# Two narrow attentions on halves of TensorE's rows, and a rotary projection by the order of its weight's columns

## The chip, the cores and the metric

One core of a Trainium2 chip runs the whole program. The time is that of the device for one execution, in microseconds (us); the figure to compare is the median of several. A profile of one more execution gives every instruction's start and length. TensorE is PE in it (its weight loads PEld), VectorE is DVE, ScalarE is ACT, GpSimd is POOL, and SyncE is SP, which issues the DMA transfers.

## What is computed

Four layers follow each other on x of shape (4, 1024, 256), each x = x + attention(xn) * silu(ffn(xn)), with xn the layernorm of x. The change touches the attentions of layers 1 and 2, both with 16 heads of 16 features and a causal mask. Layer 1:

```python
qkv = x @ w_qkv
q, k, v = jnp.split(qkv, 3, axis=-1)
...
q = _apply_rope(q, cos, sin)
k = _apply_rope(k, cos, sin)
scores = jnp.einsum('bhqd,bhkd->bhqk', q, k) * scale
...
scores = jnp.where(causal, scores, jnp.finfo(scores.dtype).min)
attn = jax.nn.softmax(scores, axis=-1)
out = jnp.einsum('bhqk,bhkd->bhqd', attn, v)
```

`_apply_rope` joins x1 * cos - x2 * sin and x2 * cos + x1 * sin, x1 and x2 being the two halves of a head's features. Layer 2 is the same without it. The inputs are float32.

## The kernel before

The program is a row of stages, each with its own tiles and semaphores and a barrier behind it. Layer 1 has the update and layernorm n1, the projection p1, the attention a1, then its other half; layer 2 has n2, p2, a2 and so on. Tile names in the profile leave out the stage's number: p_ stands for p0, p1, p2 or p3, and a_ for any attention.

`project_stage` (p0, p1, p2) works through 8 chunks of 512 tokens. Per chunk TensorE makes four tiles of queries and keys, each of six matmuls (line 416: two halves of the contraction, three products of a high and a low fp32r part), and the values (line 427). p1 also rotates: line 406 multiplies the copied tile by a permutation, GpSimd multiplies by the cosine (line 545), VectorE by the sine (514) and adds (518). Then each tile is cut into three bf16 parts, high, middle and low, by turns of ScalarE (458, 462) and VectorE (521, 524), and stored to q_parts and k_parts. SyncE loads x two chunks ahead, before it issues a chunk's stores. `rotary_project_stage` (p3 only) has its weight's columns so ordered that the two features of a rotation stand in two tiles of a pair at the same row. It needs no permutation: VectorE multiplies both by cosine and sine (722, 724), GpSimd adds (754). It loads the next x at the head of a chunk (609), behind the last chunk's stores (625, 628), and VectorE cuts that x (710) as the first thing of the chunk.

`narrow_attention_stage` (a1, a2) has 16 units, each of four heads of one batch, all 1024 positions. The six products of three parts lie as 6 x 16 = 96 rows under each other, so that one bf16 matmul of 96 rows gives a head's scores. A unit's scores are made twice. Once as pieces of one block of 128 queries by up to 512 keys (line 1263, mask 1265) into SC, of which VectorE takes row maxima (1406); 38 pieces. The maxima are negated, cut into parts (1411 and on), transposed, sent through memory and put into three more rows of the queries. Then transposed, keys by queries, as steps (1289, mask 1292) into ST, now less the maximum, and ScalarE takes exponentials from there (1379); 22 of them, up to 1024 wide. The value matmuls (1304) use 32 columns of the array per head, four heads beside each other, and add up in OT; a column of ones gives the sums. OT is copied (1387), transposed (1278) and divided (1427, 1429).

TensorE runs in the order written here: the steps of a unit mixed with its values and with the pieces of the next two units, by a table (PIECES_AT, LEAD). Four units are one turn of a loop with three turns; the last four stand behind it. Queries and keys of four units are held, and loaded four units ahead.

## Time and profile before

| | us |
|---|---|
| median of 3 runs | 4457.68 (4455.02 to 4460.19) |
| the profiled execution, its time | 4460.05 |
| its span, at a mean granted TensorE clock of 0.895 | 4458.3 |
| TensorE busy | 3545.9 (80%) |
| VectorE busy | 2136.7 (48%) |
| ScalarE busy | 1639.5 (37%) |
| GpSimd busy | 535.6 (12%) |

The program is long and its stages differ, so these shares say little about any of them; the windows further down do. p1 runs from 695 to 851 us of the span, a1 from 856 to 1457, p2 from 1880 to 1971, a2 from 1976 to 2580, p3 from 3097 to 3357. A granted clock of 1.00 is 2.4 GHz, one of 0.50 is 1.2.

### The profile page before, as it was taken

Reading aid. Unit: us, or ns where it says so; the run is one execution under the profiler, and the core shown is the slowest. Engines: PE = TensorE matmul, PEld = TensorE weight load, DVE = VectorE, ACT = ScalarE, POOL = GpSimd, SP = SyncE. Lnnn points to the kernel's source line nnn. Section 1 sums busy time; section 2 is a strip of 40 time slices with the busy share of each in tenths; the row PEclk is TensorE's granted clock in tenths of the full one; section 3 lists DMA queues with packets and bytes.
Section 4 is the critical chain, followed back from the end, with each engine's and each line's share of the span. In section 5 each row is a group of like instructions: output and inputs, shape, how many; then the busy total and the mean of one; then the engine's idle time right before and its main releaser. Section 6 shows DMA issues by size and latency. Waiting matters only on the chain. (4 is left out here: it accounts for less than half of the span.)

```text
span 4458.3 us, 66098 instructions
## 1 busy us (share of the span) xinstructions
PE 3545.9 (80%) x22056; PEld 2529.3 (57%) x22056; DVE 2136.7 (48%) x4019; ACT 1639.5 (37%) x2727; POOL 535.6 (12%) x334
## 2 busy tenths in 40 slices
PE   5798965699999555579999947936777999998978
PEld 4686854334444443453444434625666888887867
DVE  3233236677776550457777600025444666663201
ACT  3323323345556221254555601112104445443321
POOL 0011212300000000010000030020441111111310
PEclk9899977789999776788999958977888999999999
DMA  5321145644441214784444243346553222222045
GB/s 187 112 76 51 38 167 184 142 61 59 60 61 31 68 34 125 250 211 61 63 62 60 33 148 111 118 144 213 147 156 103 82 71 73 82 63 68 29 135 148
DMA packets 458304, 455.40 MB, mean 102 GB/s; under 512 B 103518, under 2 KB 377505, under 8 KB 456753
## 3 DMA queue, kind: packets, MB, share of 16 engines
q1 hardware_dynamic: 455024, 444.85, 38.8%
q0 software_dynamic: 3072, 7.83, 0.5%
q8 instruction: 126, 2.06, 0.2%
q14 instruction: 82, 0.66, 0.1%
HBM read 265.65 MB, written 187.48 MB: 102 GB/s over the span
## 5 line engine op out<-in xcount | busy, mean ns | idle before, releaser
L1406 DVE TENSOR_REDUCE a_pm<-a_SC 128x1 f32<-128x512 f32 (+3 forms) x1216 | 767.9, 660 | 261.1 <-PE a_SC L1265 147.8
L1379 ACT ACTIVATE a_pT<-a_ST 128x1024 f32<-128x1024 f32 (+3 forms) x704 | 583.2, 867 | 483.8 <-PE a_ST L1289 285.1
L1263 PE MATMUL a_SC<-a_ks,a_qs 96*128 96x512 bf16 (+3 forms) x1536 | 488.1, 348 | 87.6 <-DMA a_maskT<-in_maskT 51.5
L1289 PE MATMUL a_ST<-a_qs,a_ks 99*128 99x512 bf16 (+3 forms) x1536 | 419.2, 333 | 14.4 <-ACT a_pT L1379 7.9
L902 PE MATMUL a_O<-a_v,a_pT 128*128 128x128 f32 (+1 forms) x2816 | 415.5, 294 | 0.0
L945 ACT ACTIVATE a_prob<-a_SC,a_nmax 128x1024 f32<-128x1024 f32 (+7 forms) x288 | 225.7, 784 | 495.0 <-DVE a_nmax L987 463.8
L1263 PEld LDWEIGHTS a_SC<-a_ks,a_qs 96*128 96x128 bf16 x1536 | 150.1, 100 | 415.9 <-DVE a_pm L1406 262.6
L902 PEld LDWEIGHTS a_O<-a_v,a_pT 128*128 128x128 f32 x2816 | 373.3, 192 | 11.6
L876 PE MATMUL a_SC<-a_kp,a_qp 128*128 128x512 f32 (+2 forms) x1344 | 348.4, 391 | 29.6 <-DVE a_kp L1020 23.3
L1304 PE MATMUL a_OT<-a_pT,a_vp 128*32 128x512 f32 (+3 forms) x3072 | 327.3, 498 | 0.0
L987 DVE TENSOR_REDUCE a_nmax<-a_SC 128x1 f32<-128x1024 f32 (+7 forms) x288 | 232.3, 807 | 153.1 <-PE a_SC L879 80.6
L876 PEld LDWEIGHTS a_SC<-a_kp,a_qp 128*128 128x128 f32 x1344 | 234.2, 192 | 66.1 <-issue 33.5
L1289 PEld LDWEIGHTS a_ST<-a_qs,a_ks 99*128 99x128 bf16 x1536 | 150.5, 99 | 169.5 <-ACT a_pT L1379 50.5
L892 PE MATMUL a_T<-a_ident,a_prob 128*128 128x128 f32 x1408 | 205.5, 276 | 39.9 <-ACT a_prob L945 39.1
L218 PE MATMUL n_S<-n_wo,n_oT 128*128 128x256 f32 x768 | 192.9, 414 | 25.6 <-ACT n_oT L243 25.6
L1292 PE MATMUL a_ST<-a_maskT,a_identb 128*128 128x128 bf16 x1024 | 212.0, 221 | 0.0
L416 PE MATMUL p_Q<-p_x,p_w 128*128 128x512 f32 x576 | 162.2, 435 | 61.0 <-DVE p_w L528 49.1
L1265 PE MATMUL a_SC<-a_mask,a_identb 128*128 128x128 bf16 x1024 | 210.5, 230 | 0.0
L656 PE MATMUL p_Q<-p_x,p_w 128*128 128x512 f32 x576 | 148.6, 421 | 65.5 <-DVE p_ts L724 52.7
L1618 DVE TENSOR_TENSOR f_h<-f_U,f_sg 128x512 f32<-128x512 f32 x96 | 66.3, 690 | 270.0 <-ACT f_sg L1585 270.0
L218 PEld LDWEIGHTS n_S<-n_wo,n_oT 128*128 128x128 f32 x768 | 158.7, 210 | 56.6 <-ACT n_oT L243 26.1
L1034 POOL TENSOR_TENSOR a_qp<-a_q,a_qp 128x1024 fp32r<-128x1024 f32 (+1 forms) x33 | 84.9, 2571 | 822.9 <-ACT a_qp L939 822.9
(229 smaller groups left out, 5415.0 us busy)
## 6 DMA issues: line engine op xcount, KB each, us to landing
a_qs<-q_parts SPq DMA_DIRECT2D x192, 128.0 KB, 6.9
a_ks<-k_parts SPq DMA_DIRECT2D x192, 128.0 KB, 7.3
q<-p_fin SPq DMA_DIRECT2D x80, 256.0 KB, 3.2
xnT<-n_xnT SPq DMA_DIRECT2D x32, 512.0 KB, 2.8
p_xT<-xnT SPq DMA_DIRECT2D x32, 512.0 KB, 5.2
n_g<-g SPq DMA_DIRECT2D x32, 512.0 KB, 6.8
r_w<-in_re_w SPq DMA_DIRECT2D x16, 1024.0 KB, 8.6
a_q<-q SPq DMA_DIRECT2D x32, 512.0 KB, 4.3
```

The lines of the kernel that those rows point to most:

```text
L218: last = pe.matmul(SP_[t // 2][:, t % 2, :], oT[:, t * o_chunks + c, :], wo[:, c, :], start=(c == 0), stop=(c == o_chunks - 1))
L876: last = pe.matmul(SC[k][:, lo:hi], q[:, u, h, c, qb * P:(qb + 1) * P], key[:, u, c, lo:hi], start=term == terms[0], stop=term == terms[-1 ...
L902: last = pe.matmul(O[k][:], pT[:, k, b, :], vt[:, u, b, :], start=(b == 0), stop=(b == nb[s] - 1))
L945: act.activation(prob[:, k, 0:nb[s] * P], SC[k][:, 0:nb[s] * P], ACT.Exp, bias=nmax[:, k:k + 1], accum_out=rsum[:, s % 4:s % 4 + 1]).then_ ...
L987: dve.tensor_reduce(nmax[:, k:k + 1], SC[k][:, 0:nb[s] * P], AX, ALU.max, negate=True).then_inc(m_ready, 1)
L1263: last = pe.matmul(bank, qs[0:KR, u, j, qb * P:(qb + 1) * P], ks[0:KR, u, j, lo:hi], start=True, stop=not diag)
L1265: last = pe.matmul(bank[:, w - P:w], identb[:], mask[:], start=False, stop=True)
L1289: last = pe.matmul(src[:, j - j0, lo:hi], ks[0:KR + NR, u, j, kb * P:(kb + 1) * P], qs[0:KR + NR, u, j, kb * P + lo:kb * P + hi], start=Tr ...
L1292: last = pe.matmul(src[:, j - j0, 0:P], identb[:], maskT[:], start=False, stop=True)
L1304: last = pe.matmul(OT[32 * j:32 * j + 32, lo:hi], vp[:, u % 2, kb, j, :], pT[:, kb % 2, j, lo - kb * P:hi - kb * P], start=(kb == 0), stop ...
L1379: act.activation(dst, src, ACT.Exp).then_inc(e_ready, 1)
L1406: dve.tensor_reduce(pm[:, j:j + nh, qb, lo // 512:lo // 512 + 1], src, AX, ALU.max).then_inc(sc_used, 1)
```

## The change

In the attentions, queries and keys are kept as two fp32r parts (high and low) in place of three bf16 parts. Three products of 16 rows are 48 rows; with two rows for the maximum and zeros they fill 64, so that two heads lie on the two halves of the 128 rows, and one matmul is issued for each half. The masks are matmuls of 64 rows too, in two halves (`identh`, `maskh`, `maskTh`), 128 and 64 columns wide, so that scores and masks all use halves. SC has two buffers of two banks, and a maximum covers both halves: 20 pieces. Steps are ordered by the half of the queries, then by block of keys: 12 steps, each at most 512 wide, with 40 exponentials in all, over three banks of ST. OT is a single bank, copied twice per unit. The maxima go from `mt` to the rows of the queries without a trip through memory. The loop is written out for its first four units too.

p1 becomes a `rotary_project_stage` with one pair of tiles for q and one for k, cut into two parts, ScalarE making the high one and VectorE the low. p2 stays a `project_stage` and makes two parts.

```diff
--- before.py
+++ after.py
@@ -327,8 +327,7 @@
             ts = st.sb("ts", [P, 2, CH])
             RP = [st.ps(f"R{k}") for k in range(2)]
         if parts:
-            part = st.sb("part", [P, FS, 3, CH], BF16)
-            rest = st.sb("rest", [P, FS, CH])
+            part = st.sb("part", [P, FS, 2, CH], F32R)
         if rope or not parts:
             fin = st.sb("fin", [P, FS, CH])
...
+                        sp.dma_start(qk_out(i, u, j), part[:, j].bitcast(F32) if parts else fin[:, j % 2]).then_inc(tile_stored[j % 2], 16)
                     sp.wait_ge(v_copied, (n + 1) * VS + 2)
                     for lo, hi, dst in v_out(i, u):
                         sp.dma_start(dst, vs[:, u, lo:hi, :].rearrange("p t (c n) -> p t c n", n=P)).then_inc(v_stored[u], 16)
...
-                    def mid(j):
-                        act.wait_ge(r1_ready, n * J + j + 1)
-                        act.copy(part[:, j, 1, :], rest[:, j]).then_inc(mid_ready, 1)
...
-                            dve.tensor_tensor(rest[:, j - 1], fin[:, j - 1], part[:, j - 1, 0, :], ALU.subtract).then_inc(r1_ready, 1)
-                        if parts and j >= 2:
-                            dve.wait_ge(mid_ready, m - 2 + 1)
-                            dve.tensor_tensor(part[:, j - 2, 2, :], rest[:, j - 2], part[:, j - 2, 1, :], ALU.subtract).then_inc(tile_ready, 1)
+                            dve.tensor_tensor(part[:, j - 1, 1, :], fin[:, j - 1], part[:, j - 1, 0, :], ALU.subtract).then_inc(tile_ready, 1)
...
-PART_PAIRS = [(0, 0), (0, 1), (0, 2), (1, 0), (1, 1), (2, 0)]
+PART_PAIRS = [(0, 0), (0, 1), (1, 0)]
 HG, DH = 4, 16
+RT = 2
...
 KR = len(PART_PAIRS) * DH
-NR = 3
-PIECES_AT = [3, 7, 6, 6, 4, 4, 4, 4]
-LEAD = 14
-VALUES_AT = 0.6
-EARLY = 2
...
+NR = 2
+LEAD = 10
+MAXIMA_AFTER = 2
+HALF = 512
...
         pieces = []
...
+            for lo in range(0, (qb + 1) * P, HALF):
+                hi = min((qb + 1) * P, lo + HALF)
+                if HS * (hi - lo) <= HALF:
+                    pieces.append((qb, lo, hi, list(range(HS))))
+                else:
+                    pieces += [(qb, lo, hi, [s]) for s in range(HS)]
...
         steps = []
...
+        for h in range(2):
+            for kb in range(4 * h + 4):
+                lo = max(kb * P, h * HALF)
+                w = (h + 1) * HALF - lo
+                slots = [list(range(HS))] if HS * w <= HALF else [[s] for s in range(HS)]
+                steps.append((h, kb, lo, w, [(t, ss) for ss in slots for t in range(RT)]))
...
+        stream = [("piece", 1, LEAD + k) for k in range(NP - LEAD)]
+        stream += [("piece", 2, k) for k in range(MAXIMA_AFTER)] + [("maxima", 1, 0)]
+        stream += [("piece", 2, k) for k in range(MAXIMA_AFTER, LEAD)]
+        total = sum(piece_cost(p) for _, _, p in stream)
+        ends = [sum(step_cost((x + 1) % NS) for x in range(s + 1)) for s in range(NS)]
+        shared, seen = [[] for _ in range(NS)], 0
+        for e in stream:
+            at = next(s for s in range(NS) if ends[s] * total > seen * ends[-1])
+            shared[at].append(e)
+            if e[0] == "piece":
+                seen += piece_cost(e[2])
+        shared[1].insert(0, ("out", -1, 1))
+        shared[6].insert(0, ("out", 0, 0))
...
+        def loop(eng, body):
+            body(0, True, True)
+            with eng.Fori(1, units // NU - 1) as i:
+                body(i, False, True)
+            body(units // NU - 1, False, False)
...
+                for t in range(RT):
+                    for r, (a, b) in enumerate(PART_PAIRS):
...
+                            sp.dma_start(dst[at:at + DH, u].bitcast(F32),
+                                         src[part, bass.ds(n * (HG * DH), HG * DH), :].rearrange("(s t r) q -> t r s q", t=RT, r=DH)[t])\
+                              .then_inc(qk_loaded[u], 16)
+                    sp.dma_start(qs[t * RH + KR:(t + 1) * RH, u].bitcast(F32), zeros[:].bitcast(F32)).then_inc(qk_loaded[u], 16)
...
             def piece(i, u, p, q):
...
+                w, on_diag = hi - lo, hi == (qb + 1) * P
+                for x, s in enumerate(ss):
+                    for t in range(RT):
+                        rows = slice(t * RH, (t + 1) * RH)
+                        last = pe.matmul(bank_of(q)[:, t, x * w:(x + 1) * w], qs[rows, u, s, qb * P:(qb + 1) * P], ks[rows, u, s, lo:hi],
+                                         start=True, stop=not on_diag)
+                    if on_diag:
+                        for half in range(2):
+                            for t in range(RT):
+                                rows = slice(t * RH, (t + 1) * RH)
+                                last = pe.matmul(bank_of(q)[:, t, (x + 1) * w - P + half * RH:(x + 1) * w], identh[rows, half, :],
+                                                 maskh[rows, half, half * RH:P], start=False, stop=half == 1)
                 last.then_inc(sc_ready, 1)
...
+            def scores(i, u, s, pair):
+                h, kb, lo, w, uses = steps[s]
+                mine = [(u * UB + ubase[s] + k, *uses[k]) for k in range(pair * RT, (pair + 1) * RT)]
+                for m, _, _ in mine:
+                    pe.wait_ge(e_ready, i * NE_ + (former(m) + 1 + HELD))
+                for x in range(len(mine[0][2])):
+                    for m, t, ss in mine:
+                        rows = slice(t * RH, (t + 1) * RH)
+                        last = pe.matmul(ST[m % len(ST)][:, x * w:(x + 1) * w], ks[rows, u, ss[x], kb * P:(kb + 1) * P],
+                                         qs[rows, u, ss[x], lo:lo + w], start=True, stop=not diag[s])
+                        if x == len(ss) - 1 and not diag[s]:
+                            last.then_inc(st_ready, 1)
+                    if diag[s]:
+                        for half in (1, 0):
+                            for m, t, ss in mine:
+                                rows = slice(t * RH, (t + 1) * RH)
+                                last = pe.matmul(ST[m % len(ST)][:, x * w:x * w + (half + 1) * RH], identh[rows, half, :],
+                                                 maskTh[rows, half, 0:(half + 1) * RH], start=False, stop=half == 0)
+                                if x == len(ss) - 1 and half == 0:
+                                    last.then_inc(st_ready, 1)
+
...
+            def body(i, first, more):
+                for u in range(NU):
+                    n, n_ahead = i * NU + u, followers(u, more)
...
+                    for s in range(NS):
+                        if s + 1 < NS:
+                            nxt = (i, u, s + 1)
+                        else:
+                            nxt = (*ahead_of(i, u, 1), 0) if n_ahead else None
+                        pairs = [("scores", k) for k in range(len(steps[nxt[2]][4]) // RT)] if nxt else []
+                        work = pairs[:1] + [("values", 0)] + pairs[1:]
+                        mine = events(s, n_ahead, before(u, first))
+                        if nxt and nxt[2] == 0:
+                            first_step(nxt[0], nxt[1])
+                        for k, (kind, x) in enumerate(work):
+                            if kind == "values":
+                                values(i, u, s)
...
+                                scores(*nxt, x)
+                            for what, a, p in mine[len(mine) * k // len(work):len(mine) * (k + 1) // len(work)]:
+                                if what == "piece":
+                                    piece(*ahead_of(i, u, a), p, q)
+                                elif what == "maxima":
+                                    maxima_transpose(n + 1, q)
+                                else:
+                                    out_transpose(n + a, p, q)
+                                q = q + 1
...
+            def exps(i, u, s):
                 n = i * NU + u
-                seen = START + n * PU - skipped(u, more)
-                for kb in range(QB):
-                    act.wait_ge(av_ready, n * QB + kb + 1)
-                    for t in range(done[kb], done[kb + 1]):
-                        src, dst = st_view(t)
-                        act.wait_ge(st_ready, n * NT + t + 1)
-                        act.activation(dst, src, ACT.Exp).then_inc(e_ready, 1)
-                    if kb == 5:
-                        copy(n, 0, seen)
-                copy(n, 1, seen)
-
-            def copy(n, h, seen):
-                act.wait_ge(av_ready, n * QB + 4 * (h + 1) + 2)
-                act.wait_ge(sc_ready, seen - 1 + h)
-                act.copy(osb[:, h], OT[:, h * 512:(h + 1) * 512]).then_inc(ot_copied, 1)
-
-            def body(i, more):
+                act.wait_ge(av_ready, n * NS + s + 1 - NBUF + AHEAD)
+                for k, (t, ss) in enumerate(steps[s][4]):
+                    m = u * UB + ubase[s] + k
+                    src, dst = st_view(m, s, t, ss)
+                    act.wait_ge(st_ready, i * NE_ + m + 1)
+                    act.activation(dst, src, ACT.Exp).then_inc(e_ready, 1)
...
-    project_stage(nc, "p1", a, xnT, a["w1"], KC, KC, D, 0.25, qk_parts, token_major(vn),
-                  rope=(a["perm16"], a["cos16"], a["sin16"]), parts=True)
-    narrow_attention_stage(nc, "a1", a, q_parts, k_parts, vn, on, m_rows, B * 4)
+
+    def qk1(n, j, x):
+        i, u = divmod(n, 2)
+        dst = q_parts if j == 0 else k_parts
+        return [dst[k, i * D:(i + 1) * D, u * CH:(u + 1) * CH].rearrange("(h x r) t -> x h r t", x=2, r=DH // 2)[x] for k in range(2)]
+    rotary_project_stage(nc, "p1", a, xnT, a["w1"], 1, 1, D, 0.25, qk1, token_major(vn), (a["cos16"], a["sin16"]), parts=2)
+    narrow_attention_stage(nc, "a1", a, q_parts, k_parts, vn, on, B * 4)
     slots, slot_out = scratch("slots", (B, ES, D)), scratch("slot_out", (B, ES, D))
```

TensorE, in the steady part of a1 before: behind the values of a block (a_OT) stand pieces for the maxima (a_SC) and steps (a_ST), one matmul per head, each with its mask.

```order
L1304 MATMUL a_OT<-a_pT,a_vp 32x512 x4
L1259 REGISTER_ALU
L1263 MATMUL a_SC<-a_ks,a_qs 128x256
L1265 MATMUL a_SC<-a_mask,a_identb 128x128
L1263 MATMUL a_SC<-a_ks,a_qs 128x256
L1265 MATMUL a_SC<-a_mask,a_identb 128x128
L1284 REGISTER_ALU
L1289 MATMUL a_ST<-a_qs,a_ks 128x384
L1292 MATMUL a_ST<-a_maskT,a_identb 128x128
L1289 MATMUL a_ST<-a_qs,a_ks 128x384
L1292 MATMUL a_ST<-a_maskT,a_identb 128x128
L1259 REGISTER_ALU
```

After, the same engine between two value groups of a unit's second half; x2 is a pair of halves.

```order
L1340 MATMUL a_OT<-a_pT,a_vp 32x512 x4
L1288 MATMUL a_SC<-a_ks,a_qs 128x512 x2
L1318 MATMUL a_ST<-a_qs,a_ks 128x512 x2
L1288 MATMUL a_SC<-a_ks,a_qs 128x512 x2
L1318 MATMUL a_ST<-a_qs,a_ks 128x512 x2
L1340 MATMUL a_OT<-a_pT,a_vp 32x512 x4
L1288 MATMUL a_SC<-a_ks,a_qs 128x512 x2
L1294 MATMUL a_SC<-a_maskh,a_identh 128x128 x2
L1294 MATMUL a_SC<-a_maskh,a_identh 128x64 x2
L1318 MATMUL a_ST<-a_qs,a_ks 128x512 x2
L1288 MATMUL a_SC<-a_ks,a_qs 128x512 x2
L1294 MATMUL a_SC<-a_maskh,a_identh 128x128 x2
```

Two pieces and one and a half steps that stood in eight and more instructions are now pairs, and the second pair of a step (a_ST) stands behind the values and a piece of the first.

SyncE in p1 before, in the loop: the last stores of a chunk (p_part, then the values), and the load that follows them, which fetches x for the chunk after the next.

```order
L383 DMA q_parts<-p_part 128x3x512
L382 REGISTER_ALU
L383 DMA k_parts<-p_part 128x3x512
L382 REGISTER_ALU
L383 DMA k_parts<-p_part 128x3x512
L384 ISA
L386 ISA
L386 DMA vn<-p_v 128x4x256
L379 REGISTER_ALU
L372 ISA
L372 DMA p_xT<-xnT 128x2x512
```

After, a whole chunk of p1, from one load to the next.

```order
L598 DMA p_xT<-xnT 128x2x512
L610 DMA q_parts<-p_part 16x8x512 x4
L610 DMA k_parts<-p_part 16x8x512 x4
L617 DMA vn<-p_v 128x4x256
L598 DMA p_xT<-xnT 128x2x512
```

A chunk has eight stores of q and k in place of four. The load at its head now fetches x for the very next chunk, which VectorE cuts first of all, and it stands behind all stores of the chunk before.

## Rows read from the trace of the kernel before

**Rows 1.** Windows: busy PE, PEld, DVE, ACT, POOL; clock; DMA share; GB/s.
```profile
695.00:855.00 160.00, 112.23 (x448) 78.58 (x448) 109.68 (x137) 72.33 (x121) 44.72 (x32) 0.85 0.43 143
907.00:1440.00 533.00, 504.78 (x4001) 222.83 (x4001) 391.82 (x713) 298.73 (x371) 8.59 (x14) 0.98 0.40 53
1895.00:1965.00 70.00, 65.92 (x353) 55.49 (x352) 44.26 (x63) 59.66 (x109) 0.00 (x0) 0.98 0.75 247
3096.00:3357.00 261.00, 193.51 (x960) 164.18 (x960) 126.44 (x108) 31.36 (x44) 114.28 (x48) 0.87 0.57 156
```

**Rows 2.** Line 1411 in two stretches: duration, first and last start.
```profile
L1411 DVE TENSOR_REDUCE a_nm<-a_pm x4: 219/220/221, 1078.0 to 1180.3; 128x32 f32<-128x64 f32 x4
...
L1411 DVE TENSOR_REDUCE a_nm<-a_pm x7: 219/220/221, 1005.4 to 1219.2; 128x32 f32<-128x64 f32 x7
```

**Rows 3.** Timeline of a1, four places: start, length, engine, line, tiles.
```profile
1056.44 0.39 PE L1263 MATMUL a_SC<-a_ks,a_qs 96*128 96x512 bf16 x1 [3.36 <-issue]
...
1205.41 1.07 PE L1304 MATMUL a_OT<-a_pT,a_vp 128*32 128x512 f32 x8
1206.41 0.60 PE L1263 MATMUL a_SC<-a_ks,a_qs 96*128 96x512 bf16 x2
...
1207.13 0.27 PE L1289 MATMUL a_ST<-a_qs,a_ks 99*128 99x256 bf16 x1
1207.44 1.77 ACT L1379 ACTIVATE a_pT<-a_ST 128x768 f32<-128x768 f32 x2 [1.32 <-PE a_ST L1289]
...
1217.60 0.42 PE L1304 MATMUL a_OT<-a_pT,a_vp 128*32 128x128 f32 x8
1217.96 0.39 PE L1263 MATMUL a_SC<-a_ks,a_qs 96*128 96x512 bf16 x1
...
1431.68 5.39 ACT L1379 ACTIVATE a_pT<-a_ST 128x1024 f32<-128x1024 f32 x6 [0.51 <-PE a_ST L1289]
1432.76 0.39 PE L1289 MATMUL a_ST<-a_qs,a_ks 99*128 99x512 bf16 x1 [0.24 <-ACT a_pT L1379]
```

**Rows 4.** Timeline of fp32r matmuls, lines 416 and 1560, at full clock.
```profile
72.78 4.50 PE L416 MATMUL p_Q<-p_x,p_w 128*128 128x512 f32 x19
...
598.83 7.36 PE L1560 MATMUL f_D<-f_wd,f_h 128*128 128x256 f32 x60
```

**Rows 5.** Groups of instructions by line and form: busy, mean ns of one.
```profile
L902 PEld LDWEIGHTS a_O<-a_v,a_pT 128*128 128x128 f32 x2816 | 373.3, 192 | 11.6
L1263 PEld LDWEIGHTS a_SC<-a_ks,a_qs 96*128 96x128 bf16 x1536 | 150.1, 100 | 415.9 <-DVE a_pm L1406 262.6 <-DMA a_maskT<-in_maskT 51.9 <-issue 45.3
L1379 ACT ACTIVATE a_pT<-a_ST 128x1024 f32<-128x1024 f32 x224 | 222.7, 1024 | 240.7 <-PE a_ST L1289 130.8 <-PE a_ST L1292 108.1
L1379 ACT ACTIVATE a_pT<-a_ST 128x512 f32<-128x512 f32 x32 | 19.1, 597 | 44.5 <-PE a_ST L1292 44.5
L1406 DVE TENSOR_REDUCE a_pm<-a_SC 128x1 f32<-128x512 f32 x768 | 503.0, 687 | 136.2 <-PE a_SC L1263 80.0 <-PE a_SC L1265 38.5 <-DVE a_on L1429 5.4
L987 DVE TENSOR_REDUCE a_nmax<-a_SC 128x1 f32<-128x1024 f32 x64 | 78.4, 1225 | 98.3 <-PE a_SC L876 70.4 <-PE a_SC L879 27.9
```

**Rows 6.** Timeline of one chunk's end in the last rotary projection.
```profile
3169.72 3.69 SPq L628 DMA_DIRECT2D v<-p_v  x4
3173.46 0.87 SPq L609 DMA_DIRECT2D p_xT<-xnT  x1
3178.81 1.04 ACT L681 CAST p_x<-p_xT 128x1024 fp32r<-128x1024 f32 x1 [11.96 <-DMA p_xT<-xnT]
3179.89 1.23 DVE L710 TENSOR_TENSOR p_x<-p_xT,p_x 128x1024 fp32r<-128x1024 f32 x1 [15.52 <-ACT p_x L681]
```

**Rows 7.** Lines 625 and 609, that projection's stores and loads: min/median/max ns.
```profile
L625 SPq DMA_DIRECT2D q<-p_fin x64: 595/607/709, 3120.0 to 3346.7; - x64
...
L609 SPq DMA_DIRECT2D p_xT<-xnT x8: 463/834/881, 3097.2 to 3303.6; - x8
...
DMA to landing us min/median/max: 4.8/5.3/12.3
```

449 lines of the change are left out of this document (208 added, 241 removed).

## The prediction

> **What bounds the kernel now.** I read the page's head, then windows over the stages, then the rhythm of the narrow attention and the lengths of its parts, and last the chain of a rotary projection that has the new form already.
>
> The profiled execution has a span of 4458.3 us and a time of 4460.05 us, 2.4 us over the median of 4457.68 us; the sum below is made against 4460. The change touches four stages: the projections p1 and p2 (156 and 90 us), and the narrow attentions a1 and a2 (some 602 us each, 32 units in all). In the steady part of a1 TensorE is busy 504.8 of 533 us at a clock of 0.98, VectorE 391.8, ScalarE 298.7 [rows 1]: TensorE bounds it. The maximum that is taken once per unit gives the period: three periods from 1078.0 to 1180.3 us [rows 2], 34.1 us each. Where the loop jumps back, TensorE stands for another 3.4 us and waits for nothing that the profile shows [rows 3]. In p2 TensorE is busy 65.9 of 70 us, with the DMA engines at a share of 0.75 [rows 1]. Its 353 matmuls there are 7.35 chunks of 48, so a chunk takes 9.5 us.
>
> **The attention, part by part.** A value group of four heads and 512 columns occupies TensorE for 1.00 us until the next matmul starts, one of 128 columns for 0.36 [rows 3]: 0.213 us per 128 columns and 0.145 fixed. In 12 groups with 36 such blocks that is 9.4 us per unit, and the change leaves them as they are. What changes is the scores: 96 matmuls with 96 or 99 bf16 rows become 48 pairs, the two heads of a pair on rows 0-63 and 64-127. One fp32r matmul of 512 columns costs (4.50 - 0.39) / 18 = 0.228 us, one of 256 columns (7.36 - 0.28) / 59 = 0.12 us [rows 4], a column per cycle, as bf16 does (two of 512 and 0.60 us in all, the first then 0.22 ahead of the second [rows 3]). That two halves of the rows work at once no row shows; the nearest is the value group, eight matmuls of 32 columns of the array within 1.07 us [rows 3], so columns do. From both sides: a pair costs one matmul or two. I take one: 0.23, 0.17, 0.12, 0.06 us for 512, 384, 256, 128 columns. A unit has 4 x (6 x 0.23 + 2 x (0.17 + 0.12 + 0.06)) = 8.3 us of pairs, 32 double masks of 192 columns at 0.09 us (2.9), 9.4 of values, and 1.5 of transposes: 22 us of TensorE where there were 34.
>
> VectorE has 20 maxima for 38: 14 of 1024 elements at 1.225 us, 2 of 512 at 0.69 [rows 5] and 4 of 768 between (0.95), 22.3 us, and 2.6 us more around them: 25 us. ScalarE has 40 exponentials for 22: 28 of 512 elements at 0.60 us [rows 5], 8 of 384 (0.49), 4 of 256 (0.38), and two copies of 0.6: 23.4 us, of which neighbours overlap (six of 1.02 us in 5.39 us [rows 3, 5], so 0.15 each), some 19 us. No sum is above 25. But the sums aren't the period: with three score banks, one output bank, and everything on TensorE in order, the new order is a chain.
>
> I walk it. The last exponential of a 512-column step ends at 0. TensorE starts 0.06 later (1431.68 + 1.02, then 1432.76 [rows 3]); its values take 1.00, the maxima piece queued behind them 0.23, then comes the next step's second pair. ScalarE starts on that after 0.39 (the matmul's length) and 0.04 (1207.40 to 1207.44 [rows 3]) and does two exponentials in 1.05. Together 2.8 us. By the built order and the same prices the steps of a unit are: the first 3.3 (a copy of the output, 0.6, ahead of its values), the next three, narrow ones 4.75 together, then 3.4 (a copy again), 2.9, 3.8 (output transposes and two pieces in the chain), 3.5 (a piece waits for VectorE), 2.8, and the last three 5.2: 29.6 us. To this 0.1 us a step for a load of weights that can't be taken ahead past a wait: one of 128 fp32 columns shows 0.192 us, one of bf16 0.100 [rows 5], so between 0 and 0.2. And 0.5 us for turning the array from halves to whole and back at three groups of transposes, against the fixed 0.145 us of a value group. **Unit: 31.3 us**, 2.8 less than now, 32 times: **-90 us**.
> The Trainium skill (TensorEngine Tiling (Array Packing), Key Properties) says that a change of the tiling mode drains TensorE, and this speaks against the change, since transposes had the mode of the scores and now don't. The trace agrees as far as it goes, with 0.145 us fixed per value group [rows 3]; by the rule alone each of the six turns might cost a whole matmul's 0.39 us, and the sum would be 2 us per unit worse.
>
> Jumps back: the loop made three turns, two jumps per attention, and 4.6 us of period each: six periods with two jumps take 213.8 us [rows 2], 9.2 over six of 34.1. Now the first turn is written out ahead of it and two remain, one jump. With one jump less in each of the two stages, **-8 us** (9.2, less what a step hides). The ramp stays: 30 maxima of 1.1 us for 52 of 0.66, and 1.8 MB of loads per unit for 1.5. The loads go out four units ahead, and the rows of the maxima have five steps (15 us) for two small transfers that replace a trip through memory for which nobody waited long. Nothing.
>
> **The projections.** p1 loses its 32 rotations, and GpSimd's products, and a third part. It takes the stage that the last layer has, and that stage has a chain of its own: the load of the next x is issued behind the stores of the chunk before. [rows 6] show it: v stores from 3169.72, the load at 3173.46, ScalarE on it at 3178.81, VectorE at 3179.89 after 15.5 us of standing. With 2 pairs for 6 the chain of a chunk in p1 is: load to landing 5.3 [rows 7], split on ScalarE 1.07 and on VectorE 1.23 [rows 6], four products of 1.2 that overlap a little 4.6, the sum on GpSimd 2.4, the high part on ScalarE 1.05, the low part on VectorE 1.2, four stores of k at 0.61 [rows 7] 2.4, the v store 0.7: **20 us**. The first of these loads goes out some 31 us into the stage (the first store of [rows 7] came 22.9 us after the first load, the high and low parts and k come on top), five periods later the last, and the last two chunks need 34: 31 + 100 + 34 = 165, where it takes 156 now: **+9 us**. Bounds: -6, if half of the stores' issue lies in shadow, and +19, at 0.92 us per issue as in [rows 6].
> In p2 a cast and a subtraction of each of four tiles go, but the bytes of a chunk rise from 2.6 to 3.1 MB. With 247 GB/s at a share of 0.75 [rows 1] the engines could move 330, so 9.5 us for a chunk, what it takes now: **0**, from -5 to +6.
>
> **Sum:** 4460 - 90 - 8 + 9 = **4371 us**.
>
> **The rivals.**
> Halves one after the other (the slower side). TensorE then has 11 us more, and in the chain every wide step grows by a second matmul of the pair and of the piece, 0.46 us in eight steps and 1.3 in the rest: 36.3 us a unit, 4460 + 70 + 1 = 4531 us (4500 to 4590). It decides from a pair of 1.5 matmuls on. For it: no row-split matmul stands in this trace. Against: column-split ones do run at once. Chance 0.14.
> The Trainium skill (TensorE: Matmul & The Clock Gate, Measured speedup vs the span model) has 3.07 times for four row tiles of 512 columns; an estimate from it, with the like loss for two, is 1.3 matmuls per pair. No row here shows it.
> Weight loads bind. A unit loads weights 224 times, 96 of them fp32 of 128 columns, each at most 0.12 us (they keep up with 256 columns [rows 4]), 128 for masks at 0.06. If none hides behind the other half, 19 us of loads, 11 of values and transposes and 4 of waits make 34: no gain, 4461 us (4425 to 4480). Chance 0.10.
> The clock. TensorE will be busy about 22 of 31 us. The last layer's projection, 193.5 of 261 us busy, gets 0.87, a1 now 0.98 [rows 1]. At 0.87 the 18 us of the chain that lie on TensorE grow by 2.7, again 34 us and 4460 (4430 to 4500). Against: its gaps are under 1 us each, the projection's are of 10. Chance 0.10.
> Better than the walk: exponentials run ahead, VectorE's 25 us and 15% of waits bind, 28.5 us, 4281 us. Chance 0.12.
> The forecast, 4320 to 4425 us, has the other 0.54.
>
> **How the numbers follow.** The range 4290 to 4490 leaves out the serial halves and half of the best case. Faster by over 0.2% (9 us, about what a measurement of this kernel can tell): the forecast, the best case and 0.04 of the weight and clock cases, 0.70; within it 0.07; slower 0.23, the halves and the rest of those two.
>
> **What would show it.** Three periods of the maximum in 94 us for 102. Both matmuls of a 512-column pair within 0.02 us (0.1 with a load between), the next pair 0.23 later; 0.45 is the serial rival. TensorE's waits in a1 put down to the exponentials, ScalarE's to the scores behind a value group. A clock above 0.95 there. In p1 VectorE waiting 8 us and more for x behind the load, chunks 20 us apart. It is wrong if a unit is under 29.5 or over 33 us, or if p1 gets shorter: then its load doesn't stand behind the stores.

## The result, and the profile after

| | before | after |
|---|---|---|
| median of four runs | 4457.06 us | 4505.43 us |
| lowest and highest | 4455.02, 4460.19 | 4503.85, 4505.9 |
| span of the profiled execution | 4458.3 | 4503.5 |

The ratio is 1.0103, with a 95% interval from 1.009 to 1.0116: the changed kernel is slower by 48 us, where 89 us less had been forecast. Stage by stage, from the first to the last instruction of each stage's lines, in the two profiled executions:

| stage | before | after | difference |
|---|---|---|---|
| p1 | 159.7 | 179.0 | +19.3 |
| a1 | 603.4 | 619.5 | +16.1 |
| n2 | 97.3 | 100.0 | +2.7 |
| p2 | 94.5 | 92.0 | -2.5 |
| a2 | 606.3 | 616.0 | +9.7 |

These make 45.3 of the 45.2 us by which the spans differ. The windows of p1, of the steady part of a1 and of p2 (columns as in [rows 1], which they answer to):

```profile
693.90:873.00 179.10, 83.69 (x384) 68.96 (x384) 76.25 (x58) 34.60 (x42) 37.87 (x16) 0.75 0.48 154
936.00:1209.00 273.00, 236.70 (x2628) 116.59 (x2628) 188.01 (x221) 165.40 (x335) 4.92 (x8) 0.99 0.53 74
1917.00:2005.00 88.00, 70.48 (x384) 60.71 (x384) 32.90 (x41) 53.12 (x89) 0.00 (x0) 0.91 0.80 282
```

In a1 the records of TensorE still cover 87% of the time, at a clock of 0.99. A record is longer than the distance to the next start (0.50 us for a pair that is followed after 0.35), so this is not 87% of work. The maximum that is taken once per unit answers to [rows 2]:

```profile
L1441 DVE TENSOR_REDUCE a_nm<-a_pm x8: 219/220/222, 954.6 to 1193.3; 128x32 f32<-128x64 f32 x8
```

Seven periods in 238.7 us are 34.1 us a unit, to the tenth what it was, where 31.3 was forecast. So the steady part gained nothing, and something else lost 26 us in the two attentions. The first value matmuls of successive units tell what: 30 periods (15 per attention) took 1032.2 us before and take 1040.1; the last unit, from its first value matmul to the end of its last, took 18.5 and 18.4 us and takes 28.5 and 31.6; the ramps are 5.2 us shorter together. That is +7.9, +23.1 and -5.2. What n2's 2.7 us come from was not looked into.

The windows of the last units, before in a1, after in a1 and a2 (columns as in [rows 1]):

```profile
1436.00:1455.00 19.00, 18.41 (x163) 6.64 (x162) 0.68 (x2) 14.44 (x20) 0.00 (x0) 1.00 0.01 2
1459.00:1489.00 30.00, 23.18 (x204) 9.16 (x204) 1.36 (x4) 19.51 (x40) 0.00 (x0) 0.89 0.04 10
2588.00:2622.00 34.00, 27.15 (x206) 10.30 (x205) 1.36 (x4) 20.46 (x41) 0.00 (x0) 0.75 0.03 9
```

Before, TensorE was busy throughout at full clock. After, it stands for exponentials, and the granted clock fell to 0.50 for part of the unit.

The timeline of a wide step in a1 after, and of places where VectorE holds TensorE (they answer to [rows 3]; columns as there):

```profile
1085.74 0.50 PE L1318 MATMUL a_ST<-a_qs,a_ks 64*128 64x512 f32 x2 [0.46 <-ACT a_pT L1398]
1086.23 1.06 PE L1340 MATMUL a_OT<-a_pT,a_vp 128*32 128x512 f32 x8
1087.22 0.50 PE L1288 MATMUL a_SC<-a_ks,a_qs 64*128 64x512 f32 x2
1087.57 0.26 PE L1294 MATMUL a_SC<-a_maskh,a_identh 64*128 64x128 bf16 x4
1087.66 0.47 PE L1318 MATMUL a_ST<-a_qs,a_ks 64*128 64x512 f32 x2
...
1088.17 2.26 ACT L1398 ACTIVATE a_pT<-a_ST 128x512 f32<-128x512 f32 x4 [0.82 <-PE a_ST L1318]
...
1092.10 0.38 PE L1288 MATMUL a_SC<-a_ks,a_qs 64*128 64x256 f32 x2 [0.60 <-DVEq L1462]
...
1094.21 0.45 PE L1288 MATMUL a_SC<-a_ks,a_qs 64*128 64x384 f32 x2 [0.75 <-DVE a_pm L1437]
```

The chain is the one that was walked: ScalarE stands for the second pair of scores, which stands behind the values and a piece. But from the values (1086.23) to that pair it is 1.43 us, not 1.00 + 0.23. The piece's pair takes 0.35 until its mask starts, and the mask 0.09, which the walk didn't count either. The groups by form (columns as in [rows 5]) have the loads and the reductions:

```profile
L1288 PEld LDWEIGHTS a_SC<-a_ks,a_qs 64*128 64x128 f32 x768 | 78.1, 199 | 190.7 <-DVE a_pm L1437 89.8 <-issue 52.8 <-DMA a_maskTh<-in_maskTh 40.6
L1318 PEld LDWEIGHTS a_ST<-a_qs,a_ks 64*128 64x128 f32 x768 | 77.5, 190 | 96.9 <-ACT a_pT L1398 84.5 <-issue 10.7
L1437 DVE TENSOR_REDUCE a_pm<-a_SC 128x2 f32<-128x1024 f32 x192 | 230.1, 1222 | 133.6 <-PE a_SC L1288 106.3 <-PE a_SC L1294 27.1
```

A load takes 0.19 to 0.20 us where a bf16 one took 0.100 [rows 5]. And p1, from one load of x to the next (it answers to [rows 6]):

```profile
744.34 0.61 SPq L617 DMA_DIRECT2D vn<-p_v  x1
744.99 0.98 SPq L598 DMA_DIRECT2D p_xT<-xnT  x1
751.13 1.04 ACT L670 CAST p_x<-p_xT 128x1024 fp32r<-128x1024 f32 x1 [11.52 <-DMA p_xT<-xnT]
752.21 1.23 DVE L699 TENSOR_TENSOR p_x<-p_xT,p_x 128x1024 fp32r<-128x1024 f32 x1 [12.31 <-ACT p_x L670]
...
759.27 3.59 DVE L722 TENSOR_TENSOR p_part<-p_fin,p_part 128x1024 fp32r<-128x1024 f32 x2 [1.31 <-ACT p_part L681]
761.62 2.49 SPq L610 DMA_DIRECT2D q_parts<-p_part  x4
...
764.16 3.58 SPq L610 DMA_DIRECT2D k_parts<-p_part  x4
767.78 0.72 SPq L617 DMA_DIRECT2D vn<-p_v  x1
768.54 0.66 SPq L598 DMA_DIRECT2D p_xT<-xnT  x1
```

This chunk is 23.6 us, the others of the steady part 22.6 to 23.1. It was to be 20. Of the 3.6 us here, 2.5 lie in SyncE: k's stores start 1.3 us after its parts are there, behind q's, and the four take 3.58 us for 2.4. From the load's issue to ScalarE's start it is 6.1 us (744.99 to 751.13) for 5.3. Over the whole stage a store of k takes 0.71 us in the median.

### The profile page after: what moved, and what is told of

Same layout as the page of the kernel before. It is cut to its first block and busy times, and to the rows that moved or that the text cites. A ratio compares the mean times of both kernels' runs of the same rounds, so it can differ in the third digit from the quotient of the medians.

```text
span 4503.5 us, 68337 instructions
## 1 busy us (share of the span) xinstructions
PE 3412.4 (76%) x24040; PEld 2529.1 (56%) x24040; DVE 2016.1 (45%) x3280; ACT 1632.6 (36%) x3188; POOL 515.8 (11%) x324
## 5 line engine op out<-in xcount | busy, mean ns | idle before, releaser
L1437 DVE TENSOR_REDUCE a_pm<-a_SC 128x2 f32<-128x1024 f32 (+3 forms) x640 | 694.7, 1116 | 353.7 <-PE a_SC L1288 210.1
L1398 ACT ACTIVATE a_pT<-a_ST 128x512 f32<-128x512 f32 (+2 forms) x1280 | 642.3, 555 | 441.1 <-PE a_ST L1326 275.5
L1288 PE MATMUL a_SC<-a_ks,a_qs 64*128 64x512 f32 (+3 forms) x1536 | 344.5, 453 | 109.2 <-DMA a_maskTh<-in_maskTh 69.1
L1318 PE MATMUL a_ST<-a_qs,a_ks 64*128 64x512 f32 (+3 forms) x1536 | 318.4, 417 | 114.4 <-ACT a_pT L1398 96.8
L1288 PEld LDWEIGHTS a_SC<-a_ks,a_qs 64*128 64x128 f32 x1536 | 156.3, 200 | 366.1 <-DVE a_pm L1437 178.5
L645 PEld LDWEIGHTS p_Q<-p_x,p_w 128*128 128x128 f32 x768 | 163.9, 216 | 184.9 <-DVE p_x L699 92.5
L1318 PEld LDWEIGHTS a_ST<-a_qs,a_ks 64*128 64x128 f32 x1536 | 154.9, 191 | 194.5 <-ACT a_pT L1398 172.9
L881 PE MATMUL a_T<-a_ident,a_prob 128*128 128x128 f32 x1408 | 206.1, 277 | 40.2 <-ACT a_prob L934 39.3
L743 POOL TENSOR_TENSOR p_fin<-p_tc,p_ts 128x1024 f32<-128x1024 f32 x64 | 152.1, 2395 | 470.7 <-DVE p_ts L713 442.5
L881 PEld LDWEIGHTS a_T<-a_ident,a_prob 128*128 128x128 f32 x1408 | 154.0, 141 | 51.6 <-ACT a_prob L934 43.5
L1572 PE MATMUL f_G<-f_x,f_wg 128*128 128x512 f32 x576 | 150.4, 397 | 40.9 <-DVEq L1665 37.8
```

What stands on the lines that cost most here:

```text
L645: last = pe.matmul(QP[m % len(QP)][:, x], wt[a][:, c, at:at + P], xs[b][:, n % 2, c, :], start=term == terms[0], stop=term == terms[-1])
L881: last = pe.transpose(T[m % 2][:, b % 4 * P:(b % 4 + 1) * P], prob[:, k, b * P:(b + 1) * P], ident[:])
L1288: last = pe.matmul(bank_of(q)[:, t, x * w:(x + 1) * w], qs[rows, u, s, qb * P:(qb + 1) * P], ks[rows, u, s, lo:hi], start=True, stop=not o ...
L1318: last = pe.matmul(ST[m % len(ST)][:, x * w:(x + 1) * w], ks[rows, u, ss[x], kb * P:(kb + 1) * P], qs[rows, u, ss[x], lo:lo + w], start=Tr ...
L1398: act.activation(dst, src, ACT.Exp).then_inc(e_ready, 1)
L1437: dve.tensor_reduce(dst, src, AX, ALU.max).then_inc(sc_used, 1)
```

## Experiments

**1. p1's and p3's load ahead of the stores.** The question is whether p1's chunk is the chain through SyncE or the transfers themselves.

```diff
-                if 0 < n < 2 * B - 1:
-                    sp.wait_ge(x_ready, n)
-                    load(n + 1)
+                if n + 2 < 2 * B:
+                    sp.wait_ge(x_ready, n + 1)
+                    load(n + 2)
```

> In both rotary projections (p1 and p3) the load of x goes out two chunks ahead, before the stores of its own chunk, as p2's loads do; all else is the changed kernel. Theory, that p1's chunk of 23.6 us (one load at 744.99, the next at 768.54) is the chain load, split, products, parts, nine issues of about 0.75 us, next load: a chunk falls to what its busiest part needs, TensorE's 11.6 us or SyncE's nine issues and their landings, 12 to 14 us, p1 from 175 to 100 to 125 us, and the program from 4505 to 4430 to 4455 us. Rival, that the DMA transfers themselves (2.1 MB stores of 16-row pieces a chunk) take the 23 us: the load lands later and p1 stays above 160 us. p3's chunk is 31 us with its stores and should gain 0 to 40 us in all.

4388.07 us (4382.85 to 4393.22), a ratio to before of 0.9846 (0.983 to 0.9862). Windows of p1 and p3:

```profile
693.00:804.00 111.00, 74.71 (x384) 63.94 (x384) 76.19 (x58) 34.29 (x42) 37.93 (x16) 0.85 0.77 249
3067.00:3282.00 215.00, 182.03 (x960) 154.57 (x960) 133.36 (x108) 30.81 (x44) 117.39 (x48) 0.94 0.68 193
```

p1 is 111.0 us for 179.0, p3 214.1 for 264.8; the same transfers go at 249 GB/s where it was 154. The chain was the bound, and in the untouched p3 as well, by more than was expected (51 us, not up to 40). The program was expected at 4430 to 4455 without p3's share; with p3's 51 us added back it is 4439. TensorE's clock in p1 rises from 0.75 to 0.85, while it is busy for 67% of the stage and not 47%. The attentions stay (619.1 and 614.1). All of the changed projection's loss, and more, was the place of one DMA in SyncE's order.

**2. What a pair costs, by itself.** A stage of bare matmuls behind a1, each form a row of its own.

```diff
+            for k in range(48):
+                pe.matmul(B_[k % 8][:], w[R[k % 2], k // 2 % 8, :], x[R[k % 2], k // 2 % 2, :], start=True, stop=True)
...
+            for k in range(12):
+                for t in range(2):
+                    pe.matmul(B_[(2 * k + t) % 4][:], w[R[t], k % 8, :], x[R[t], k % 2, :], start=True, stop=True)
+                for j in range(4):
+                    pe.matmul(B_[4 + k % 4][32 * j:32 * j + 32, :], wf[:, j, :], xf[:, k % 2, :], start=True, stop=True)
```

> The disputed cost by itself: a stage behind a1 runs rows of independent matmuls on TensorE with nothing to wait for: one fp32r matmul of 128 rows, bf16 of 128 rows, one half alone, pairs of halves in fp32r and bf16 of 512, 256 and 128 columns, with 64 and 32 stationary columns, value groups alone and by turns with pairs and with whole matmuls, double masks, and pairs by turns with transposes. The rest of the program is the changed kernel, the stage's own time comes on top. Theory weight loads: a fp32r pair of 512 columns shows 0.31 to 0.36 us as in the attention, the bf16 pair 0.22 to 0.25, the pair with 32 stationary columns 0.22 to 0.25, and a pair of 256 columns costs much more than half of one of 512. Rival, the streams of two halves share something: the bf16 pair or the pair with fewer stationary columns shows the same 0.31 to 0.36, and 256 columns cost half. Rival, it is the attention's waits: the fp32r pair alone shows 0.23.

The groups by line: count, min/median/max ns of one, first and last start, form. They are 24 fp32r pairs of 512 columns (1532), as many in bf16 (1534), 48 fp32r pairs of 128 columns (1542), 24 value groups alone (1549), 12 turns of a pair and a value group (1552), 24 double masks (1562), and 12 turns of a pair and a transpose (1565).

```profile
L1532 PEld LDWEIGHTS bm_B<-bm_x,bm_w x48: 182/184/185, 1542.5 to 1548.2; 64*128 64x128 f32 x48
L1532 PE MATMUL bm_B<-bm_x,bm_w x48: 385/386/499, 1542.5 to 1548.4; 64*128 64x512 f32 x48
L1534 PEld LDWEIGHTS bm_B<-bm_xb,bm_wb x48: 92/94/97, 1548.2 to 1553.4; 64*128 64x128 bf16 x48
L1534 PE MATMUL bm_B<-bm_xb,bm_wb x48: 376/376/387, 1548.2 to 1553.6; 64*128 64x512 bf16 x48
L1542 PE MATMUL bm_B<-bm_x,bm_w x96: 218/272/283, 1570.4 to 1575.8; 64*128 64x128 f32 x96
L1549 PE MATMUL bm_B<-bm_xf,bm_wf x192: 592/592/617, 1584.4 to 1604.6; 128*32 128x512 f32 x192
L1552 PE MATMUL bm_B<-bm_x,bm_w x24: 490/492/502, 1605.1 to 1620.8; 64*128 64x512 f32 x24
L1562 PE MATMUL bm_B<-bm_xb,bm_wb x96: 189/203/227, 1639.3 to 1641.3; 64*128 64x128 bf16 x48, 64*128 64x64 bf16 x48
L1565 PE MATMUL bm_B<-bm_x,bm_w x24: 477/491/498, 1641.3 to 1648.9; 64*128 64x512 f32 x24
```

In a row of their own kind fp32r pairs start 0.23 us apart (0.25 with the first of them), bf16 pairs 0.22: two halves cost what one matmul costs, and neither the streams nor the loads show. At 128 columns a fp32r pair takes 0.11 us and a bf16 pair 0.06: there the fp32r weights show, since the streams are equally fast at 512. A value group alone takes 0.86 us, a turn of pair and values (1620.8 - 1605.1) / 11 = 1.43, so 0.34 us come on top where the shape changes twice. A turn of pair and transpose is 0.69 us; less the pair's 0.23 and 0.11 for a transpose (their distance in a row, in the attention) it is 0.34 again. A double mask alone takes 0.085 us. With a whole fp32r matmul in the pair's place it was 1.42, so the halves have no part in that. This is what the third expectation had, a pair of 0.23: at 512 columns neither its loads nor its streams cost anything in a row of its kind. The 0.32 to 0.34 us of the attention must come from what stands around it.

**3. The same in the company that it has in the attention.** Pairs with a double mask behind them, in three makes; values by turns with bf16 pairs and with two pairs.

```diff
+            for k in range(24):
+                for t in range(2):
+                    pe.matmul(B_[(2 * k + t) % 8][:], w[R[t], k % 8, :], x[R[t], k % 2, :], start=True, stop=True)
+                masks(k)
```

> The bench stage again, now with a pair of halves in the company that it has in the attention: pairs followed by a double mask (four small bf16 matmuls), in fp32r and in bf16, with 128 and with 64 stationary columns, 512 and 128 columns wide; two pairs and then two masks; value groups by turns with one bf16 pair, with two fp32r pairs and with two bf16 pairs. Theory, that a fp32 weight load is exposed whenever the work ahead of it is shorter than the load: pair and masks 0.41 us a turn in fp32r (0.32 for the pair), 0.30 in bf16, between them with 64 stationary columns; two pairs and two masks 0.73, not 0.82; a turn with values 0.1 us shorter with a bf16 pair than the 1.42 of a fp32r pair; two fp32r pairs 0.23 more than one. Rival, that bf16 masks behind fp32r matmuls cost a change of type: two pairs and two masks give the 0.1 back as well, but fewer stationary columns give nothing, and values by turns are the same for both.

```profile
L1538 PEld LDWEIGHTS bm_B<-bm_x,bm_w x48: 183/187/187, 1527.0 to 1536.6; 64*128 64x128 f32 x48
L1538 PE MATMUL bm_B<-bm_x,bm_w x48: 477/477/498, 1527.0 to 1536.6; 64*128 64x512 f32 x48
L1542 PEld LDWEIGHTS bm_B<-bm_xb,bm_wb x48: 93/94/95, 1537.0 to 1543.9; 64*128 64x128 bf16 x48
L1542 PE MATMUL bm_B<-bm_xb,bm_wb x48: 377/377/377, 1537.0 to 1544.0; 64*128 64x512 bf16 x48
L1546 PEld LDWEIGHTS bm_B<-bm_x,bm_w x48: 133/133/134, 1544.2 to 1552.6; 64*64 64x64 f32 x48
L1546 PE MATMUL bm_B<-bm_x,bm_w x48: 423/424/424, 1544.3 to 1552.6; 64*64 64x512 f32 x48
L1559 PE MATMUL bm_B<-bm_x,bm_w x48: 392/432/473, 1562.2 to 1570.6; 64*128 64x512 f32 x48
L1564 PE MATMUL bm_B<-bm_xb,bm_wb x24: 377/386/387, 1571.0 to 1585.5; 64*128 64x512 bf16 x24
L1569 PE MATMUL bm_B<-bm_x,bm_w x48: 388/442/501, 1586.8 to 1605.4; 64*128 64x512 f32 x48
```

A turn of pair and double mask is 9.6 / 23 = 0.417 us in fp32r (1538), 0.30 in bf16 (1542) and 0.36 in fp32r with 64 stationary columns (1546). The turns go with the loads: 0.187, 0.094 and 0.133 us each. Less a pair alone (0.23, in bf16 0.22) and the double mask (0.085) the turns leave 0.10, 0 and 0.05 us, and this is what the load is longer than the double mask ahead of it, with 0.01 for the bf16 one. Two pairs and then two masks (1559) took 0.73, not 0.83, since the second load hides behind the first pair. With values by turns a bf16 pair gives 14.5 / 11 = 1.32 for 1.43, and a second fp32r pair (1569) adds 0.23. So of the 0.34 us on top of pair and values 0.10 is the fp32r load, and 0.24 is left for the two changes of shape. The rival, a price for the change of type, is refuted: fewer stationary columns gave nearly half of the excess back, and values by turns differ. All of this came out as expected. A fp32r load is hidden behind a wide matmul and shows about 0.1 us behind a double mask or a group of another shape. In a unit of a1 11 of the 48 pairs stand behind another pair; the other 37 stand behind a mask, values or a transpose.

The Trainium skill (TensorE: Matmul & The Clock Gate, Weight-path perf modes — Fast Weight Load (FWL) and DoubleRow) says that the fast load is on for 128 weights of a type other than FP32. The rows agree: 0.094 us in bf16 against 0.184 in fp32r for the same 128 columns.

**4. The attention with bf16 operands.** TensorE's scores read two resident tiles of zeros; the scores are left out in effect, all else stays.

```diff
-qs[rows, u, s, qb * P:(qb + 1) * P], ks[rows, u, s, lo:hi],
+q16[rows, s, qb * P:(qb + 1) * P], k16[rows, s, lo:hi],
...
-ks[rows, u, ss[x], kb * P:(kb + 1) * P], qs[rows, u, ss[x], lo:lo + w],
+k16[rows, ss[x], kb * P:(kb + 1) * P], q16[rows, ss[x], lo:lo + w],
```

> The scores' operands are two resident bf16 tiles of zeros in place of the loaded fp32r parts (loads, waits, masks, values, maxima and exponentials stay; the scores are left out in effect, all are zero). If the length of a pair sets the unit, and its fp32 weight loads set the pair: PE busy per unit falls from 29.4 to about 25 us and the unit from 34.2 to 30 to 32 us, 60 to 120 us in the program. If the chain through ScalarE and VectorE sets it whatever a pair costs: the unit stays above 33.5 us. If the pair is bound by streaming two halves: nothing changes at all, pairs of 512 columns still start 0.31 us and more apart.

4401.35 us (4400.53 to 4402.16), 104 under the changed kernel. The once-per-unit maximum (1445 here), and a window of four units:

```profile
L1445 DVE TENSOR_REDUCE a_nm<-a_pm x7: 219/219/223, 951.2 to 1137.7; 128x32 f32<-128x64 f32 x7
```

```profile
933.80:1060.60 126.80, 102.87 (x1313) 43.30 (x1312) 93.24 (x110) 82.77 (x168) 2.46 (x4) 0.98 0.61 84
```

Six periods in 186.5 us are 31.1 us for 34.1, as the first expectation had it: the fp32r loads are 3.0 us of a unit, 94 us in 30 periods. This nearly is the prediction's 31.3, but those hold 1.2 us for loads. Without them the walk gives 30.1, and 1.0 us is missing in it. The last units stay long (28.7 and 26.2 us).

**5. The loop written out.**

```diff
-            with eng.Fori(1, units // NU - 1) as i:
-                body(i, False, True)
+            for i in range(1, units // NU - 1):
+                body(i, False, True)
```

> The attention's loop is written out (four bodies of four units, no jump back); the rest is the changed kernel. If the one jump of each attention costs the 10 us in a1 and 7 us in a2 that the periods around it show, both go: 4505 less 12 to 17 us. Rival, that fetching new instructions costs the same wherever the code is new: no change, within 3 us.

4496.87 us (4483.76 to 4508.58), 9 under the changed kernel, with a spread that reaches over it. In the profiled execution a1 is 606.2 us for 619.5: the two units behind the jump, which take 39.7 and 38.9 us in the changed kernel, take 34.0 each. 12 to 17 us had been expected. On another order (below) the same edit gave nothing. That the jump costs something in its place is shown, what it costs the program isn't.

**6. Both pairs of scores ahead of the values** (with the early loads), and **7.** the same with the loop written out.

```diff
-                        work = pairs[:1] + [("values", 0)] + pairs[1:]
+                        work = pairs + [("values", 0)]
```

> On top of the run with early loads (4388): TensorE makes both pairs of the next step's scores before it takes the values of the step before, instead of one before and one behind. Theory chain (31.0 us a unit in bf16, 34.2 in fp32r, where TensorE is busy 29.4): the second pair stood behind 1 us of values and a piece, ScalarE waits for it; moved ahead, ScalarE's exponentials run on, and the unit falls to 31 to 33 us, 4388 less 40 to 100. Rival, TensorE's own row of work is the bound and its 4.3 us of gaps are VectorE's: the unit stays within 0.5 us. Rival, slower: values now start half a microsecond later, since the second pair needs the first exponential of its own step for its bank, and TensorE stands for it in each of 8 wide steps: up to 4 us more a unit, 4388 plus up to 128.

> The run with both pairs first and the loads early, and the attention's loop written out as well. If a jump back costs what the unrolled run showed in its profile (a1 shorter by 13 us, a2 by 6), this is 10 to 20 us under the run with both pairs first; rival: within 4 us, as that run's median said.

4436.98 us (4432.16 to 4448.68) and 4446.14 us (4429.99 to 4476.26), 49 and 58 us over the 4388 of the first experiment.

```profile
L1441 DVE TENSOR_REDUCE a_nm<-a_pm x7: 219/222/222, 887.3 to 1110.2; 128x32 f32<-128x64 f32 x7
```

Six periods in 222.9 us are 37.2: the slower rival. The second pair needs a bank that the first exponential of its own step frees, and the values now stand behind that wait.

**8. The old attention with the new projection.** Three bf16 parts throughout, p1 by column order, both loads early.

```diff
-    project_stage(nc, "p1", a, xnT, a["w1"], KC, KC, D, 0.25, qk_parts, token_major(vn),
-                  rope=(a["perm16"], a["cos16"], a["sin16"]), parts=True)
+    rotary_project_stage(nc, "p1", a, xnT, a["w1"], 1, 1, D, 0.25, qk1, token_major(vn), (a["cos16"], a["sin16"]), parts=3)
```

> One part of the change alone, in a better form: the attentions and p2 as before (three bf16 parts, whole rows), p1 by weight column order with three bf16 parts, and the loads of x in p1 and p3 two chunks ahead. If the stages add up as their spans say: p1 156 to 110 to 125 us, p3 264 to 214, a1 and a2 at their old 601 and 604: 4457 - 31 to 46 - 50 = 4361 to 4376, under the changed kernel with early loads (4388), so that the halves cost 12 to 27 us net. Rival, that the middle and low parts bind p1 on VectorE (11 us of it a chunk and more): p1 stays at 140 and the sum is 4390.

4391.15 us (4388.25 to 4403.55), the sum that the rival gave and not the 4361 to 4376 of the theory. p1 is 131.4 us, between the two, and 20 over that of two parts; it has twelve stores and a third part a chunk, and which of them costs this wasn't tested. So both stages with the projection by column order, its load in the right place, are worth some 70 us together: 28 in p1, and 49 in p3, where only the load moved, less 4 in the attentions. The halves change nothing on top of it (ratios to before of 0.9854 here and 0.9846 in experiment 1): against this run's own attentions (608.4 and 605.3) they lose 20 us, and they win 20 in p1.

**9. Half of each exponential.** Half of the probabilities is left out.

```diff
-                return bank[:, 0:w], pT[:, s % NBUF, ss[0], t, 0:w]
+                return bank[:, 0:w // 2], pT[:, s % NBUF, ss[0], t, 0:w // 2]
```

> The changed kernel, but ScalarE takes exponentials of the first half of each tile's columns only (the other half of the probabilities is left out). Theory, that the last unit of an attention (28.5 and 31.6 us, 18.5 before) is the bare chain of exponentials and values: it falls to 20 to 23 us. In the steady part the walk has 1.05 us of two exponentials in each step's chain; 0.3 to 0.5 us less in eight steps: a unit from 34.2 to 30.5 to 32. Rival, TensorE in order and VectorE set the steady unit whatever ScalarE takes: it stays above 33.5, and only the last unit gains.

4441.4 us (4435.98 to 4451.1). The once-per-unit maximum and the last unit of a1:

```profile
L1443 DVE TENSOR_REDUCE a_nm<-a_pm x8: 219/220/220, 955.7 to 1180.5; 128x32 f32<-128x64 f32 x8
```

```profile
1435.00:1459.00 24.00, 19.93 (x201) 8.39 (x198) 1.37 (x4) 11.61 (x39) 0.00 (x0) 1.00 0.05 13
```

Seven periods in 224.8 us, 32.1 a unit, just over the range of the chain theory and well under 33.5: ScalarE is in the chain though it is busy for 60% of the time. Last units take 23.6 us for 28.5 and 31.6, and the clock there is 1.00, so part of this gain is the clock's.

**10. One piece ahead of the values** (with the early loads), where TensorE waits for exponentials anyway.

```diff
-for what, a, p in mine[len(mine) * k // len(work):len(mine) * (k + 1) // len(work)]:
+cut = [0, (len(mine) + 1) // 2, (len(mine) + 1) // 2, len(mine)] if len(work) == 3 else [len(mine) * x // len(work) for x in range(len(work) + 1)]
+for what, a, p in mine[cut[k]:cut[k + 1]]:
```

> On top of the run with early loads (4388): of the two pieces of a wide step the first stands ahead of the values, while TensorE waits for exponentials anyway, and no longer between the values and the second pair of scores. Theory chain: each of some eight steps is shorter by the 0.335 us of that piece, a unit falls from 34.2 by 1 to 2.7 us, the program to 4300 to 4356. Rival, slower: the piece stands for its bank, which VectorE's maximum of 1.23 us has not freed, and now holds the values too: unit up by 0.5 to 3 us, 4400 to 4480. Rival, TensorE's busy 29.4 and other waits take the gain: within 0.5 us a unit, 4388 within 15.

4375.05 us (4368.7 to 4400.72), a ratio to before of 0.9832 (0.9797 to 0.9866), the fastest median of all. Undisturbed units take 32.8 and 33.5 us for 33.5 and 34.0, a gain of 0.5 to 0.7, under the 1 to 2.7 of the theory, and by the program's time it can't be told from experiment 1. The last units became longer, 33.3 and 35.9 us, though they have no pieces to move (only the place of two groups of transposes differs). Their windows have clocks of 0.70 and 0.64:

```profile
1389.00:1423.00 34.00, 27.67 (x200) 10.77 (x204) 1.36 (x4) 19.12 (x39) 0.00 (x0) 0.70 0.03 9
2502.00:2540.00 38.00, 30.39 (x208) 11.26 (x204) 1.36 (x4) 19.94 (x41) 0.00 (x0) 0.64 0.03 8
```

With the changed kernel's 28.5 us at 0.89 and 31.6 at 0.75 these make a line of 3 us per 0.1 of clock; continued to 1.00 it gives an estimate of 25 us. Of the 10.0 and 13.1 us that the last units lost, some 7 would then be the chain and 3 and 6 the clock.

**11. TensorE kept busy in the last unit,** and **12.** both pieces ahead of the values.

```diff
+                                if not n_ahead and s:
+                                    pe.wait_ge(sc_used, count(q_first) + len(SC))
+                                    for bank in SC:
+                                        pe.matmul(bank[:, 1, :], ks[RH:P, u, 0, 0:P], qs[RH:P, u, 0, 0:HALF], start=True, stop=True)
```

> On top of the run with a piece ahead of the values (4375; steady unit 32.8 to 33.5, but last units of 33.3 and 35.9 us at granted clocks of 0.70 and 0.64, where the kernel before had 18.5 at 1.00): in the last unit, behind each pair of scores, TensorE makes two matmuls of 512 columns that nobody reads. Theory, that the last unit is long because TensorE stands in it for exponentials and is then granted half its clock: the clock there is 0.9 to 1.0 again, the last units 25 to 28 us, the program 10 to 18 us under 4375. Rival, the last unit is the bare chain of 40 exponentials and 12 value groups at any clock: the idle matmuls only delay it, 0 to 5 us longer each.

> The run with TensorE kept busy, and both pieces of a wide step ahead of the values. Theory chain: the second piece only stands behind the second pair, where TensorE waits for exponentials too, so nothing is gained, and its wait for a bank now holds the values: unit up by 0.3 to 1.5 us, 10 to 50 us over the run with one piece ahead. Rival: the gain of one piece ahead repeats, a unit 0.3 to 1 us shorter, 10 to 30 us under it.

4379.69 us (4367.97 to 4387.98): no gain, where 10 to 18 us had been expected. The last units of a1 and a2:

```profile
1383.00:1413.00 30.00, 27.53 (x230) 12.90 (x230) 1.37 (x4) 18.26 (x38) 0.00 (x0) 1.00 0.04 10
2503.00:2552.00 49.00, 47.95 (x236) 21.08 (x234) 1.37 (x4) 18.74 (x39) 0.00 (x0) 0.51 0.02 6
```

In a1 the clock is 1.00 throughout, as the theory had it; the unit takes 30.0 us for 33.3, not the 25 to 28 expected. In a2 the clock fell to 0.50 at the unit's start, ahead of the first filler, where TensorE had gaps of 0.4 to 0.8 us, and with TensorE busy for 98% of the window it didn't rise again: 48.5 us. So at full clock a last unit is 30.0 us with these fillers in it. What it is without them at full clock no run shows; by the estimate above, 25, the fillers themselves cost 5 us. Whether a filler from an earlier point would have kept the clock wasn't tried.

Both pieces ahead: 4582.64 us (4564.79 to 4587.93). A unit is (1125.2 - 886.7) / 6 = 39.7 us:

```profile
L1446 DVE TENSOR_REDUCE a_nm<-a_pm x7: 220/220/222, 886.7 to 1125.2; 128x32 f32<-128x64 f32 x7
```

The direction was foreseen (a piece's wait for its bank holds the values), its size wasn't: 6 us a unit, four times the upper end, and part of it at a clock of 0.92 in this stretch (870 to 1160 us) against 0.98 in experiment 10.

## Why the prediction was wrong

**The steps of the walk** held in kind: three banks and one order make a chain of exponentials, values, piece and second pair, and experiments 9, 10 and 12 move the unit by moving parts of that chain, though 10 by less and 12 by far more than the walk gave. In size the walk was 1.0 us a unit short without its loads (30.1, and 31.1 in experiment 4). A part is known: the 0.5 us for turning the array at three groups of transposes is by experiment 2 three times 0.34, or 0.24 without the load. The rest stays open.

**"I take one: 0.23, 0.17, 0.12, 0.06 us"** is right for a pair in a row of its kind (0.23, 0.12 and, for 128 columns, 0.11). It failed for a pair in its place. Behind a mask or behind values, pairs take 0.32, 0.28, 0.21 and 0.15 us in the trace, against 0.22, 0.17, 0.11 and 0.06 with bf16 operands; behind another pair, one of 512 columns takes 0.23 there too.

**"0.1 us a step for a load of weights that can't be taken ahead past a wait"** is the step that failed, a term that was mis-sized. The 0.1 us was right; the count wasn't. It comes with every pair behind a mask or a change of shape, 37 pairs in a unit, not 12 steps: 3.0 us for 1.2 by experiment 4. That is 1.8 of the 2.8 us by which the unit missed its 31.3, and the 1.0 above is the rest. The rival of the weight loads, with a chance of 0.10, named the loads and the unit of 34 us, but not how it comes about: it had TensorE's own sum bind with 19 us of loads, and they cost 3.0. Its 4461 us holds neither the last units nor p1. That the unit came out at 34 us is luck of that sum.

**"2.8 less than now, 32 times"** is the second failure, and it needed no experiment. The last unit of an attention was never 34.1 us: it was 18.5, with nothing but its steps, 22 wide exponentials and values. Now TensorE stands for exponentials in a chain of 12 steps, and loses its clock on top. It was to give 2.8 us and costs 10.0 and 13.1. With bf16 operands (experiment 4) 30 periods take 946.3 us for 1032.2, a gain of 86, of which the last units alone take 18 back.

**The halves in turn** is refuted: the two matmuls of a pair start 0.004 us apart, and the next pair 0.23 us later. **The clock** didn't fall in the steady part (0.99), but it did in the last units: 0.89 in a1 and 0.75 in a2.

**Jumps, -8:** one jump is gone, but the two units behind the one that is left take 39.7 and 38.9 us in a1 and 39.3 and 35.3 in a2, 10 and 6 over two steady ones, where two jumps cost 9.2 in a1 and 10.5 in a2. Some 3 of the 8 us came.

**p1, +9 with a bound of +19:** it measured +19.3, just past the bound. The chain was right, and experiment 1 shows it. The six loads that stand behind stores go out 22.9 us apart for 20: k's stores were sized at 0.61 us each and take 0.71 in the median, they stand behind q's, and x is there after 6.1 us, not 5.3.

**p2, 0 from -5 to +6:** -2.5. The transfers went at 282 GB/s at a share of 0.80, which makes 352 for a share of one where the estimate had 330.

The Trainium skill (TensorE: Matmul & The Clock Gate, Measured speedup vs the span model) led to an estimate of 1.3 matmuls per pair; the bare pair measures 1.0. The other rule that was weighed (TensorEngine Tiling (Array Packing), Key Properties), the drain at a change of mode, agrees with the 0.24 to 0.34 us that a value group or a transpose between pairs costs on top. By the rule alone each of the six turns might have cost 0.39; measured, two of them cost 0.34 together with the load. Beside values whole matmuls pay it as well; at the transposes it is new, some 1.0 us a unit by experiment 2, where 0.5 had been counted.

## What to carry to other kernels

Price a matmul with the neighbours that it will have: in the rows of experiment 3 a load shows as far as it is longer than the masks ahead of it, so a change from two-byte to four-byte weights is paid per short neighbour, not per wait. In a loop that overlaps units, take the sum for the steady part and the ends apart, since the last unit loses what was mixed into it. And where a stage is a chain of small steps, look first at the place of each load in its queue: moving one DMA ahead of the stores, in two stages, was worth 117 us here, more than any other edit.

## What was not expected of the hardware

- fp32r weights of 128 columns load in 0.184 us and of 64 columns in 0.133, where bf16 takes 0.094. Pairs of 128 columns take 0.11 us in fp32r and 0.06 in bf16, and at 256 columns a fp32r pair takes 0.12: there the load hardly shows.
- A value group between fp32r matmuls costs 0.34 us on top (1.43 less 0.86 and 0.23), and 0.24 between bf16 pairs. In fp32r it is the same beside halves and beside whole matmuls.
- In a2 of experiment 11 the granted clock fell to 0.50 in a stretch with gaps of 0.4 to 0.8 us and stayed there through the last unit's 48 us, with TensorE busy for 98% of it, while in a1 the same instructions ran at 1.00.
